# A threshold search in straight-line code on VectorE, and ranks found two experts at a time

## The diff under test

VectorE's loop over search steps becomes straight-line code. `bit` and `lift` become constants of each step (the latter a table, `lifts`, filled once, beforehand), the threshold is raised between the second and the third mask, and the last step of a search makes neither candidates nor a base. The threshold's two halves are joined directly into `spread`. The rank stage goes by four pairs of experts (k) where it went by two groups of four (g), in another order on VectorE, TensorE and ScalarE. A lookup is announced after each half, `find_rows` can work on one half, and does so for expert 0; a gather waits for the half of the rows that it reads. The loops over search steps of TensorE and ScalarE remain.

```diff
@@ -787,31 +783,33 @@
...
-            def prefixes(g):
-
+            def prefixes(k):
+
+                g, m = k // 2, k % 2
                 if g:
                     pe.wait_ge(b_ch, 2)
                 for w, ready in enumerate((b_eq, b_gt)):
-                    for e in range(g * HE, (g + 1) * HE):
+                    for e in range(2 * k, 2 * k + 2):
                         pe.wait_ge(ready, e + 1)
                         for b in range(BLK):
                             at = (e % 2 * BLK + b) * HALF
-                            last = pe.matmul(B[2 * w + e % HE // 2][:, at:at + HALF],
+                            last = pe.matmul(B[2 * w + m][:, at:at + HALF],
                                              gteq[:, w, e, b * 128:(b + 1) * 128], upto_b[:], start=True, stop=True)
-                        if e % 2:
-                            last.then_inc(b_px, 1)
...
-            def ranks_before_columns(g):
-
-                pe.wait_ge(b_to, 4 * g + 4)
-                if g:
+                    last.then_inc(b_px, 1)
+
+            def ranks_before_columns(k):
+
+                pe.wait_ge(b_to, 2 * k + 2)
+                pe.wait_ge(b_fr, k)
+                if k >= 2:
                     pe.wait_ge(b_ta, 2)
-                to = B[4][:, 0:4 * HE].rearrange("p (w e b) -> p w e b", w=2, e=HE)
-                pe.matmul(to[:, :, :, 0], before_b[:], totals[:, g, :, :, 0], start=True, stop=True)
-                pe.matmul(to[:, :, :, 1], before_b[:], totals[:, g, :, :, 1], start=True, stop=False)
-                pe.matmul(to[:, :, :, 1], ones_b[:], totals[:, g, :, :, 0], start=False, stop=True)
+                of = totals[:, k // 2, :, k % 2 * 2:k % 2 * 2 + 2, :]
+                to = B[4][:, 0:8].rearrange("p (w e b) -> p w e b", w=2, e=2)
+                pe.matmul(to[:, :, :, 0], before_b[:], of[:, :, :, 0], start=True, stop=True)
+                pe.matmul(to[:, :, :, 1], before_b[:], of[:, :, :, 1], start=True, stop=False)
+                pe.matmul(to[:, :, :, 1], ones_b[:], of[:, :, :, 0], start=False, stop=True)
                 for b in range(BLK):
-                    last = pe.matmul(B[4][:, 4 * HE:5 * HE], ones_b[:], totals[:, g, 1, :, b],
+                    last = pe.matmul(B[4][:, 8:10], ones_b[:], of[:, 1, :, b],
                                      start=(b == 0), stop=(b == BLK - 1))
                 last.then_inc(b_pf, 1)
 
...
@@ -835,7 +833,7 @@
                 pe.wait_ge(b_ta, 1 + e // 2)
                 pe.wait_ge(b_be, e + 1)
                 if e >= 1:
-                    pe.wait_ge(b_ro, e)
+                    pe.wait_ge(b_ro, 2 * e)
                 if e >= LOOK:
                     pe.wait_ge(c_ve, e - LOOK + 2)
                     pe.wait_ge(c_gT, 2 * (e - LOOK + 2))
...
                                          begun[:, e % 2, b, c * 128:(c + 1) * 128], table[:, e, b, :],
                                          start=(b == 0), stop=(b == BLK - 1))
-                last.then_inc(b_lo, 1)
+                    if c % 4 == 3:
+                        last.then_inc(b_lo, 1)
 
             prefixes(0)
             ranks_before_columns(0)
+            prefixes(1)
             prefix_changes(0)
             lookup(0)
+            ranks_before_columns(1)
             prefix_changes(1)
-            prefixes(1)
-            ranks_before_columns(1)
+            prefixes(2)
+            ranks_before_columns(2)
             lookup(1)
+            prefixes(3)
             prefix_changes(2)
+            ranks_before_columns(3)
             prefix_changes(3)
             for e in range(2, LOOK):
                 lookup(e)
...
-            def keep_totals(g):
-
-                for n in range(4):
-                    act.wait_ge(b_px, 4 * g + n + 1)
-                    act.copy(totals[:, g, n // 2, n % 2 * 2:n % 2 * 2 + 2, :],
-                             B[n][:, 0:2 * BLK * HALF].rearrange("p (e b n) -> p e b n", e=2, b=BLK)[:, :, :, HALF - 1]
+            def keep_totals(k):
+
+                g, m = k // 2, k % 2
+                for w in range(2):
+                    act.wait_ge(b_px, 2 * k + w + 1)
+                    act.copy(totals[:, g, w, 2 * m:2 * m + 2, :],
+                             B[2 * w + m][:, 0:2 * BLK * HALF].rearrange("p (e b n) -> p e b n", e=2, b=BLK)[:, :, :, HALF - 1]
                              ).then_inc(b_to, 1)
...
                 act.copy(table[:, 2 * k:2 * k + 2, :, 0:HALF + 1], table_bank(k)).then_inc(b_ta, 1)
 
             keep_totals(0)
+            keep_totals(1)
             keep_table(0)
             keep_table(1)
-            keep_totals(1)
+            keep_totals(2)
+            keep_totals(3)
             keep_table(2)
             keep_table(3)
...
@@ -1454,17 +1463,17 @@
             def start_search(bits):
 
                 step = 1 << (bits - 2)
-                dve.memset(bit[:], float(step))
                 for k in range(3):
-                    dve.memset(lift[:, k:k + 1], (k + 1) * step / 4)
                     dve.memset(base[:, k:k + 1], (k + 1) * step / 4 - (k == 2) / 2)
                     last = dve.memset(cand[:, k:k + 1], (k + 1) * step - (k == 2) / 2)
                 last.then_inc(b_in, 1)
 
-            def count(numbers):
-
-                half = FIRST_PART * 128
-                for k, part in ((2, slice(BY_ACT, GN)), (0, slice(0, GN)), (1, slice(0, half)), (1, slice(half, GN))):
+            half = FIRST_PART * 128
+            MASKS = ((2, slice(BY_ACT, GN)), (0, slice(0, GN)), (1, slice(0, half)), (1, slice(half, GN)))
+
+            def count(numbers, masks):
+
+                for k, part in masks:
                     dve.tensor_scalar(reach[:, k, part], numbers[:, part], cand[:, k:k + 1], None, ALU.is_ge
                                       ).then_inc(b_mk, 1)
 
...
             def search(numbers, t, first, last, prepare=None):
 
 
-                def step(i, ends):
+                count(numbers, MASKS)
+                if prepare is not None:
+                    prepare()
+                for i in range(first, last + 1):
+                    bit = 4.0 ** (last - i)
                     dve.wait_ge(b_fo, i)
                     dve.tensor_copy(column_counts[:], B[4][:, 0:3 * E]).then_inc(b_cf, 1)
                     dve.wait_ge(b_tt, i)
                     dve.scalar_tensor_tensor(out=met[:], in0=B[3][:, 0:3 * E], scalar=wanted_s[:], in1=own_s[:],
                                              op0=ALU.is_ge, op1=ALU.mult, accum_out=gain[:]).then_inc(b_kb, 1)
                     dve.wait_ge(b_kb, i)
-                    dve.scalar_tensor_tensor(out=cand[:], in0=gain[:].to_broadcast([128, 3]), scalar=bit[:],
-                                             in1=base[:], op0=ALU.mult, op1=ALU.add).then_inc(b_ca, 1)
-                    dve.scalar_tensor_tensor(out=t, in0=gain[:], scalar=bit[:], in1=t, op0=ALU.mult,
+                    if i < last:
+                        dve.scalar_tensor_tensor(out=cand[:], in0=gain[:].to_broadcast([128, 3]), scalar=bit,
+                                                 in1=base[:], op0=ALU.mult, op1=ALU.add).then_inc(b_ca, 1)
+                        dve.wait_ge(b_ca, i - (first > 1))
+                        count(numbers, MASKS[0:2])
+                    dve.scalar_tensor_tensor(out=t, in0=gain[:], scalar=bit, in1=t, op0=ALU.mult,
                                              op1=ALU.add).then_inc(b_tu, 1)
-                    dve.wait_ge(b_ca, i)
-                    if not ends:
-                        count(numbers)
+                    if i < last:
+                        count(numbers, MASKS[2:4])
                     dve.wait_ge(b_tu, i)
-                    dve.tensor_scalar(bit[:], bit[:], 0.25, None, ALU.mult)
-                    dve.tensor_scalar(lift[:], lift[:], 0.25, None, ALU.mult).then_inc(b_nx, 1)
-                    dve.wait_ge(b_nx, i)
-
-                    dve.scalar_tensor_tensor(out=base[:], in0=lift[:], scalar=t, in1=low[:], op0=ALU.add,
-                                             op1=ALU.add).then_inc(b_ba, 1)
-                    dve.wait_ge(b_ba, i)
-
-                count(numbers)
-                if prepare is not None:
-                    prepare()
-                with dve.Fori(first, last) as i:
-                    step(i, False)
-                step(last, True)
+                    if i < last - 1:
+                        at = 3 * (i - 1)
+                        dve.tensor_tensor(base[:], t.to_broadcast([128, 3]), lifts[:, at:at + 3], ALU.add
+                                          ).then_inc(b_ba, 1)
+                        dve.wait_ge(b_ba, i - 2 * (first > 1))
 
 
             dve.memset(thr[:], 0.0)
...
             dve.wait_ge(b_th, 1)
-            dve.scalar_tensor_tensor(out=thr_b[:], in0=thr_i[:, 0:1], scalar=16, in1=thr_i[:, 1:2],
-                                     op0=ALU.logical_shift_left, op1=ALU.bitwise_or).then_inc(b_th, 1)
-            dve.wait_ge(b_th, 2)
```

(129 more changed lines are left out.)

3 lines of the change are left out of this document (1 added, 2 removed).

## The computation

```python
x_flat = x.reshape(N, Dd)              # N = 128 * 176 tokens, Dd = 128
logits = x_flat @ Wr                   # 8 experts
probs = jax.nn.softmax(logits, axis=0)
vals, idx = jax.lax.top_k(probs.T, C)  # C = 1024 tokens for each expert
selected = x_flat[idx]
h = gelu(einsum('ecd,edf->ecf', selected, W1) + b1)
out_e = einsum('ecf,efd->ecd', h, W2) + b2
output = zeros_like(x_flat).at[idx.reshape(-1)].add(vals[..., None] * out_e)
```

## Baseline

| | |
|---|---|
| time, median of 3 runs | 1011.22 us (1007.03 to 1012.81) |
| the profiled execution's own time | 1008.37 us |
| its span | 1006.5 us |
| TensorE busy | 899.9 us (89%) |
| VectorE busy | 651.5 us (65%) |
| GpSimd busy | 646.5 us (64%) |
| search, first masks to last step | about 730.7 to 781.8 us |
| comparisons begin | 783.19 us |
| first gather begins | 794.26 us |
| first transpose of gathered rows | 811.71 us |
| TensorE's granted clock, 728 to 812 us | 0.50 of full speed |

### Its profile

The page is one execution under the profiler, slowest core; times in us unless marked ns, Lnnn a source line. Parts: engine busy times, 40 slices in busy tenths (PEclk is TensorE's granted clock), DMA queues, the critical chain, the costliest instruction groups (busy, mean ns, idle before and its releaser), DMA issues.

```text
span 1006.5 us, 25418 instructions
## 1 busy us (share of the span) xinstructions
PE 899.9 (89%) x6911; PEld 851.3 (85%) x6911; DVE 651.5 (65%) x2364; ACT 711.7 (71%) x1691; POOL 646.5 (64%) x768
## 2 busy tenths in 40 slices
PE   8999999999999999999999999999545579997742
PEld 7999999999999999999999999998434357775641
DVE  6777777777777777777777777777577834211100
ACT  4888888888888888888888888887435145553211
POOL 3766766776776676677677677665100378888885
PEclk9999999999999999999999999999755579998957
DMA  7344344344344334434434433447220023333332
GB/s 242 98 130 114 108 121 124 108 119 123 109 109 132 112 106 123 122 108 119 124 110 116 125 109 107 128 112 233 66 48 0 22 52 43 42 42 42 38 37 24
DMA packets 108511, 99.35 MB, mean 99 GB/s; under 512 B 35263, under 2 KB 90047, under 8 KB 108223
## 3 DMA queue, kind: packets, MB, share of 16 engines
q1 hardware_dynamic: 96063, 90.36, 31.9%
q0 software_dynamic: 11264, 8.40, 6.4%
q10 hardware_dynamic: 1152, 0.20, 0.1%
HBM read 70.92 MB, written 27.98 MB: 98 GB/s over the span
## 4 chain that ended last, share of the span: by engine, by line
PE 77%; POOL 9%; DVE 7%; issue 4%; DMA 1%; ACT 1%; SPq 0%; DVEq 0%; ACTq 0%; POOLq 0%
PE bank L399 11%; PE bank L400 11%; PE bank L401 11%; PE bank L627 9%; POOL out L1763 7%; PE bank L670 5%; PE bank L572 4%; PE bank L637 4%; PE bank L662 3%; PE bank L893 3%; PE bank L666 3%; PE bank L905 2%; PE bank L583 2%; DVE reach L1468 2%; PE bank L640 2%
## 5 line engine op out<-in xcount | busy, mean ns | idle before, releaser
L1677 POOL TENSOR_TENSOR parts<-xs,parts 128x858 fp32r<-128x858 f32 x124 | 250.3, 2019 | 13.4 <-ACT parts L938 13.2
L954 ACT ACTIVATE shared<-bank,bup_s 128x352 f32<-128x352 f32 x256 | 134.6, 551 | 33.2 <-PE bank L401 33.2
L1689 POOL TENSOR_TENSOR rs<-rs,half_s 128x3 f32<-128x3 f32 x128 | 118.8, 928 | 10.0
L938 ACT CAST parts<-xs 128x858 fp32r<-128x858 f32 x128 | 115.7, 904 | 8.3 <-DMA xs<-in_x 4.4
L399 PE MATMUL bank<-parts 128*128 128x286 f32 x384 | 121.3, 316 | 0.3 <-DVE parts L1214 0.3
L1753 POOL DMA_INDIRECT xs<-xm_dram,row x64 | 62.8, 982 | 89.0 <-DVE row L1612 69.8
L1682 POOL TENSOR_TENSOR parts<-shared,parts 128x352 fp32r<-128x352 f32 x64 | 60.8, 951 | 88.5 <-ACT parts L959 88.5
L1763 POOL DMA_INDIRECT out<-lg_y,row x64 | 100.7, 1573 | 21.9 <-issue 18.6
L401 PE MATMUL bank<-parts 128*128 128x286 f32 x384 | 113.5, 296 | 0.0
L400 PE MATMUL bank<-parts 128*128 128x286 f32 x384 | 113.1, 295 | 0.0
L979 ACT ACTIVATE xm<-h,shift,rs 128x128 f32<-128x128 f32 x192 | 94.4, 494 | 16.5 <-POOL shift L1696 16.5
(11 more groups left out here) (216 smaller groups left out, 2532.4 us busy)
## 6 DMA issues: line engine op xcount, KB each, us to landing
xs<-in_x SPq DMA_DIRECT2D x128, 429.0 KB, 3.3
w_s<-in_w SPq DMA_DIRECT2D x2, 2048.0 KB
out<-h SPq DMA_DIRECT2D x64, 56.0 KB
xm_dram<-xm SPq DMA_DIRECT2D x64, 56.0 KB
out<-h SPq DMA_DIRECT2D x64, 55.5 KB
xm_dram<-xm SPq DMA_DIRECT2D x64, 55.5 KB
shared<-in_txt SPq DMA_DIRECT2D x64, 32.0 KB, 2.9
out<-h SPq DMA_DIRECT2D x64, 32.0 KB
```

Of the source, the lines that this page charges most:

```text
L938: act.copy(xs_hi[:, part, :], xs[:, par, part, :]).then_inc(s_xh, 1)
L954: act.activation(hid[:, m, 0:2 * TOK], of[:, 0:2 * TOK], ACT.Relu, bias=bup_s[:, m:m + 1]).then_inc(s_ra, 1)
L1677: pool.tensor_tensor(xs_lo[:, part, :], xs[:, par, part, :], xs_hi[:, part, :].bitcast(f32), ALU.subtract).then_inc(s_xl, 1)
L1689: pool.tensor_tensor(rs[:, 1, :], rs[:, 0, :], half_s[:, 0:3], ALU.pow).then_inc(s_r[1], 1)
```

## Measured

The kernel needs nearly the same time, 0.23% less.

The changed kernel takes 1006.15 us (median of 20 runs, 1004.54 to 1010.17) where the kernel before took 1009.3 us beside it (20 runs, 1006.77 to 1012.81). The ratio is 0.9977, 95% interval 0.9968 to 0.9986: about 2.3 us faster. The medians alone lie 3.2 us apart; what follows goes by the ratios and their intervals.

The account below looks back on a forecast made before the run. Serial search and rank stages stand ahead of balanced TensorE and GpSimd, so earlier gathers pay only if TensorE starts earlier. 3.8 us saved less 1.5 lost gave 2.3 us faster, about 1008.9 us; 8 in 10 between 1005.0 and 1012.2.

Parts of the forecast that it names:

- The search's saving: Search steps on VectorE: 13 looped steps save 2.2 us, two search ends 0.7 us each, merged spread 0.2; about 3.8 us.
- The raising of the threshold: Search, VectorE: the threshold update, now between masks, stands in slack; no cost was counted for it.
- The rank stage's loss: Rank stage: expert 2's lookup behind the last prefix changes starts TensorE's transposes about 1.5 us later relative to the comparisons.
- The sooner gathers lost in waits: GpSimd: expert 0's first half arrives some 2.5 us sooner, but the early start is lost waiting for weighted rows.
- The stretch behind the transposes: Experts: TensorE without a gap from 811.71 to about 884.5 us, GpSimd back to back to the end; no term given.
- Written-out steps at the looped pace: Search, slower outcome: 1.6 us saved against 1.5 to 3 us lost in ranks, about 1012.5 us; no separate chance.
- The lookups at their old distance: Rank stage, faster outcome: the lookups keep their old distance, giving about 1006 us; no separate chance.

## Looking back

### Why the prediction was right in its sum, and where its steps missed

The forecast was 2.3 us faster, 0.2%, from 3.8 us saved in the search less 1.5 us lost in the rank stage. Measured were 2.3 us, interval 1.4 to 3.2 us. The forecast time, 1008.9 us, was counted from 1011.2 us, a median of three runs; over 20 runs each the medians are 1009.3 us before and 1006.15 us after, inside the stated 1005.0 to 1012.2. That the difference agrees to the decimal is partly luck: measured alone, the saving was some 0.6 us and the loss some 0.9 us larger than forecast, and the two nearly cancel.

The main cause is the search. With its part alone the kernel took 1005.71 us where the kernel before took 1009.37, ratio 0.9956; from the first masks to the comparisons it takes 48.1 us instead of 52.5. VectorE stands in the chain of every step, so what its loop and the making of its constants cost on that chain came back.

- **The search's saving, forecast as 3.8 us: right in kind, too small.** It measured 4.4 us. The forecast took 0.17 us off each of 13 looped steps, a wait ahead of the copy of the counts; it called that wait the time after TensorE's last matmul, but the figures are VectorE's own idle time. Counted from the start of TensorE's last count matmuls, the copy comes 0.24 us sooner than in a looped step (0.38 us instead of 0.62 us). The written-out last step of the kernel before has 0.47 us there, so about 0.15 us is the loop's. The rest is probably the wait for `base`, which in a looped step ended with the counts (both near 742.0 us) and now ends 0.37 us ahead of them; no run separates the two. The 13 distances from step to step lost 2.70 us in all (19.31 + 22.53 - 18.07 - 21.07, from first to last `met` of each search): 11 lost about 0.23 us each, and the two to the written-out last steps 0.06 us each. The rest, 0.78 and 0.91 us, came at the two ends, with the short last step and the joined spread, and was forecast nearly as it was (0.7 us, and 0.7 + 0.2 us). The Trainium skill, "Advanced Engine Details and Errata", section "Control Flow Timing", gives about 51 ns for a branch and about 108 ns for a compare-and-branch. If a loop's turn is one of each, an estimate from these figures is 0.16 us, near the 0.15 us of this trace; what a turn consists of the trace doesn't show.
- **The raising of the threshold, forecast as in slack: slightly off.** Standing between the masks it lengthens a step's masks by 0.08 us (1.51 us instead of 1.43 us). That takes back what the candidates gain with a constant for a column in memory (0.16 us instead of 0.22 us).
- **The rank stage's loss, forecast as 1.5 us: right as a delay, too small as a cost.** Transposes came 29.91 us after the comparisons instead of 28.52, 1.39 us later. The reason given, that expert 2's lookup now stands behind the last prefix changes, was right for most of it: with that lookup moved ahead of them alone, they came at 28.82 us. In time the rank part alone, without the new search, cost 2.4 us, interval 1.5 to 3.3 us (ratio 1.0024). At an equal mean granted clock of 0.928 it cost 1.1 us (medians of 1011.4 and 1010.3 us); why its runs had the lower clocks more often stays open.
- **The sooner gathers lost in waits: right for this kernel.** The first gather came 2.7 us sooner after the comparisons, and GpSimd then waited 6.28 us for weighted rows. It isn't so at every clock. With ten matmuls of no use added ahead of the experts, the clock is full earlier and GpSimd binds sooner: then the same sooner gather puts expert 2's first scatter 100.7 us after the comparisons, where with the old rank stage and the same matmuls it stands at 102.8 us.
- **The stretch behind the transposes, taken as fixed: wrong, and left out of the sum.** The forecast moved TensorE's chain as a whole, and called it free of gaps; in the profile before it waits 0.68 us up to 814.3 us and 0.87 us up to 821.6 us. GpSimd, called back to back to the end, waits 2.5 us near the end for an earlier scatter to land, in both profiles. The same instructions from the first transposes to the first down matmul took 16.86 us before, 19.47 us after, and 14.39 us in the changed kernel with the ten matmuls added, by the granted clock. Together with a slower start (1.6 us), where the clock averaged 0.91 instead of 1.00 over the first 20 us, that hid the whole gain in the pair of profiles. The timed runs show it too: of the 20 runs of the changed kernel, seven took 1004.5 to 1005.4 us at a mean granted clock of 0.932 or 0.933, six 1005.5 to 1007.7 us at 0.929, and seven 1006.9 to 1010.2 us at 0.925 to 0.928. The Trainium skill, "TensorE: Matmul & The Clock Gate", section "What's actually happening", says that the number of slow matmuls at a start varies from run to run for one kernel. The traces agree: the kernel with the search's part alone has the program of the kernel before from the comparisons on, and TensorE was near full clock some 9.5 us after its first transposes in its profile, some 2.5 us after them in the profile before.
- **The two other outcomes that it named.** Written-out steps at the looped pace, the way to a slower kernel, fell: a step went from 3.25 to 3.01 us. The lookups at their old distance were given about 1006 us, but 1011.2 less the 3.8 us of the forecast's own sum is 1007.4 us; and they did not keep it, as the transposes show.

The search's 4.4 us less the transposes' 1.4 us would be 3.0 us, and less the 2.4 us that the rank part cost alone, 2.0 us. Both lie inside the measured interval; which of them holds stays open.

### What to carry to other kernels

When a chain of small steps passes through one engine each time, what that engine spends on its loop and on making constants is on the path: 0.23 us in each of 11 steps here, and 0.8 to 0.9 us at the end of each search. An engine that starts sooner wins only up to the next engine that binds, so work out which one binds at either clock: here the new rank order lost time (ratio 1.0024) at the clock that the kernel had, and in the profiles with the added matmuls it shortened GpSimd's chain by 2 us. And where TensorE idles ahead of dense work that bounds the end, cheap matmuls in the gaps are worth a try: ten took the changed kernel from a ratio of 0.9977 to 0.9930. They pay where TensorE binds and not by themselves: they took the kernel with the search's part alone from 0.9956 to 0.9949, which isn't resolved, and the kernel before to 0.9980.

### What the runs showed of the hardware

Two things were unexpected. The clock can stay at 1.2 GHz while TensorE is busy: in the profile after, TensorE was at work for all of 816 to 820 us at a granted 0.50. And it can fall during dense work: in the profile before, it was at 1.00 from 816 to 824 us, and averaged 0.53 from 826 to 828 us with TensorE busy for all of 824 to 828 us; the last wait ahead of that was 0.87 us, up to 821.6 us. With the matmuls added to the kernel that has the search's part alone, it fell in the same way, to an average of 0.54 from 810 to 812 us. With them added to the kernel before, it was at 0.50 from 814 to 820 us with TensorE busy throughout, and first transposes to first down matmul took 17.77 us, no less than the 16.86 us without them. So they don't hold the clock in every execution.
